# Sixteen expert tiles moved into the drain of the attention stage, with their own tables and buffers

## The edit

`FILL` names the places of the drain (step, quarter) at which tiles 0 to 15 are worked on; `PLAN_A` and `PLAN_B` those at which VectorE does the steps of two tables. The first table counts only the full tiles that the groups routed so far (0 to 10) have filled; the second covers the remaining 53 tiles. The first 16 tiles have 16 row buffers and 16 result buffers (laid over buffers of earlier stages), load their `w1` straight from DRAM, and use banks 4 to 7 of PSUM, one bank for the turned tile and one for the second product. Gamma is applied by ScalarE at the eviction of the turned tile in both phases. GpSimd's 16 stores of the first phase stand behind its last scatter. The second phase has eight result buffers in place of four, and unrolls 16 tiles ahead of its loop in place of 8.

```diff
+NA = 16
+NB = NX - NA
+        FILL = {(NG + 2, 0): (0,), (NG + 2, 1): (1,), (NG + 2, 3): (2, 3), (NG + 3, 1): (4,), (NG + 3, 2): (5,),
+                (NG + 3, 3): (6, 7), (NG + 4, 2): (8,), (NG + 4, 3): tuple(range(9, NA))}
+        PLAN_A = {(NG, 0): range(1, 6), (NG, 2): range(6, 10), (NG, 3): range(10, 14), (NG + 1, 0): range(14, 19)}
+        PLAN_B = {9: range(1, 6), 10: range(6, 11), 11: range(11, 16), 12: range(16, 21)}
...
 def _(sp):
+            sp.wait_ge(s_tab, ROWS_A)
+            for k in range(4):
+                sp.wait_ge(c_scat[k], 16 * T * (3 if k < 3 else 2))
+            sp.wait_ge(c_res, NW)
+            def load_w1(i):
+                e = sp.value_load(ti[0:1, 1, i:i + 1], min_val=0, max_val=E - 1)
+                sp.dma_start(w1x[:, i % NW, :], w1[bass.ds(e, 1)].rearrange("o p h -> (o p) h")).then_inc(p_w1[i], 16)
+            for i in range(NA):
+                r = sp.value_load(ti[0:1, 0, i:i + 1], min_val=0, max_val=E * REGION - P)
+                sp.dma_start(er_a[:, i, :], rows[bass.ds(r, P), :]).then_inc(p_in[i], 16)
+                if i < NW:
+                    load_w1(i)
+            for i in range(NW, NA):
+                sp.wait_ge(e_f1, i - NW + 1)
+                load_w1(i)
+            sp.wait_ge(s_tab, TABLE_A + 1)
...
 def _(pool):
+            for i in range(NA):
+                store(i, Step(i, i))
             tiles3(pool, store, 0)
...
 def _(act):
+                    nc.scalar.activation(ext[:, on.k(1), :], src[:, 0:P], ACT.Copy, scale=cols[:, 2:3]).then_inc(e_xt, 1)
+                    filled(body3, u, t)
...
 def _(pe):
+                if isinstance(i, int) and i == 1:
+                    pe.wait_ge(b_pt, T * NG)
+                    pe.wait_ge(b_sub, T * NG)
+                    pe.wait_ge(s_wexp, 32 * E)
+                    pe.wait_ge(s_tab, ROWS_A)
...
+                    if on.first(1):
+                        dst = bank[6]
+                        need(pe, e_xt, i - 1)
...
+                    if on.first(2):
+                        w1i = w1x[:, (i - 2) % NW, :]
+                        pe.wait_ge(p_w1[i - 2], 16)
...
+                    if on.first(3):
+                        dst = bank[7]
+                        need(pe, e_o, i - 3)
...
+                    filled(body3, u, t)
...
 def _(dve):
+                if on(4):
+                    need(dve, e_f2, i - 3)
+                    if on.first(4):
+                        r, o, src = er_a[:, i - 4, :], eo_a[:, i - 4, :], bank[7]
...
+                if on(0):
+                    if on.first(0):
+                        r = er_a[:, i, :]
+                        dve.wait_ge(p_in[i], 16)
...
+                    if not on.first(0):
+                        e = dve.value_load(ti[0:1, 1, bass.ds(i, 1)], min_val=0, max_val=E - 1)
+                        need(dve, e_f1, i - 1)
+                        v_.tensor_copy(w1c[:, on.k(0), :], w1_sb[:, bass.ds(e, 1), :].rearrange("p o h -> p (o h)")
+                                       ).then_inc(e_w1, 1)
...
+                        for n in PLAN_A.get((u, t), ()):
+                            table_a(n)
+                        for i in FILL.get((u, t), ()):
+                            body3(i, Step(i, i))
+                            for n in PLAN_B.get(i, ()):
+                                table_b(n)
```

More of the change, by code:

```diff
@@ L52 @@
 CB = 3 * T * H
-C_END = C_TILE + NX * E
+C_END = C_TILE + NB * E
 def constants():
@@ L68, in constants @@
     c[:, C_HALF:C_HALF + 16] = -0.5
-    c[:, C_TILE:C_END] = np.repeat(np.arange(NX), E)
+    c[:, C_TILE:C_END] = np.repeat(np.arange(NB), E)
     i = np.zeros((P, NT + 1), np.int32)
@@ L103, in build @@
         sel_bf = sb("sel_bf", [P, P], BF16)
-        w_raw = sb("w_raw", [P, TOK, D])
-        w_sc = sb("w_sc", [P, TOK, D])
+        tok_area = sb("tok_area", [P, NA * ROWW])
+        w_raw = tok_area[:, 0:TOK * D].rearrange("p (j d) -> p j d", j=TOK)
+        w_sc = tok_area[:, TOK * D:2 * TOK * D].rearrange("p (j d) -> p j d", j=TOK)
+        xt = tok_area[:, 2 * TOK * D:2 * TOK * D + 2 * TOK * P].rearrange("p (k c) -> p k c", k=2)
+        er_a = tok_area[:, :].rearrange("p (i d) -> p i d", i=NA)
         cols = sb("cols", [P, 4 + H])
@@ L132, in build @@
         nm1 = sb("nm1", [P, 2, T * TOK])
-        xt = sb("xt", [P, 2, TOK * P])
         x_flat = xs[:, :, :, :].rearrange("p a j e -> p (a j e)")
@@ L140, in build @@
         nm2 = sb("nm2", [P, 2, T])
-        xn = sb("xn", [P, 2, T, D])
-        xnt = sb("xnt", [P, 2, T * P])
+        xn_area = sb("xn_area", [P, NA * D])
+        xn = xn_area[:, 0:2 * T * D].rearrange("p (k t d) -> p k t d", k=2, t=T)
+        xnt = xn_area[:, 2 * T * D:2 * T * D + 2 * T * P].rearrange("p (k c) -> p k c", k=2)
+        eo_a = xn_area[:, :].rearrange("p (i d) -> p i d", i=NA)
         qt = sb("qt", [P, 2, T * P])
@@ L167, in build @@
         pos = sb("pos", [P, 4, T], I32)
[L169 to L173, removed]
+        te = sb("te", [1, 13, E + 5])
+        tei = sb("tei", [1, 3, E], I32)
+        tga = sb("tga", [1, 2, NA, E])
+        tg = x_flat[0:1, 0:2 * NB * E].rearrange("p (a i e) -> p a i e", a=2, e=E)
+        tn = sb("tn", [1, 4, NB])
         ti = sb("ti", [1, 2, NX], I32)
         pad = sb("pad", [P, ROWW])
-        er = sb("er", [P, 8, ROWW])
+        er_b = sb("er_b", [P, 8, ROWW])
         ex = sb("ex", [P, 2, D])
         ext = sb("ext", [P, 2, P])
+        NW = 12
+        w1x = tok_out[:, :, :].rearrange("p t d -> p (t d)")[:, 0:NW * HID].rearrange("p (i h) -> p i h", i=NW)
         w1c = x_flat[:, 2048:2048 + 2 * HID].rearrange("p (k h) -> p k h", k=2)
         hidt = x_flat[:, 3072:3072 + 2 * HID].rearrange("p (k c t) -> p k c t", k=2, c=HC)
-        eo = sb("eo", [P, 4, D])
+        eo_b = sb("eo_b", [P, 8, D])
         s_cst = sem("s_cst"); s_wtok = sem("s_wtok"); s_watt = sem("s_watt"); s_wexp = sem("s_wexp")
@@ L205, in build @@
         s_tab = sem("s_tab"); s_pad = sem("s_pad"); s_padr = sem("s_padr")
+        p_in = [sem(f"p_in{i}") for i in range(NA)]
+        p_out = sem("p_out")
+        p_w1 = [sem(f"p_w1{i}") for i in range(NA)]
         e_in = [sem(f"e_in{i}") for i in range(8)]
@@ L208, in build @@
         e_ht = sem("e_ht"); e_f2 = sem("e_f2"); e_o = sem("e_o")
-        e_out = [sem(f"e_out{i}") for i in range(4)]
+        e_out = [sem(f"e_out{i}") for i in range(8)]
         x_t = x.rearrange("a (s j) e -> (a s) (j e)", j=TOK)
@@ L234, in build @@
         V_SET = 3
-        TABLES = 20
+        ROWS_A = 15
+        TABLE_A = 18
+        TABLES = TABLE_A + 20
         SET_UP = 12
@@ L265, in __call__, with first, turn, filled @@
                 return not isinstance(self.i, int) or 0 <= self.i - s < NX
+            def first(self, s):
+                return isinstance(self.i, int) and self.i - s < NA
             def k(self, s, ways=2):
                 return (self.c - s) % ways
+            def turn(self, s):
+                if isinstance(self.i, int):
+                    return 16 * ((self.i - s - NA) // 8 + 1)
+                return (self.i - (NA + 16 + self.c)) * 2 + 16 * ((16 + self.c - s) // 8 + 1)
+        def filled(body, u, t):
+            if isinstance(u, int):
+                for i in FILL.get((u, t), ()):
+                    body(i, Step(i, i))
         def tiles3(eng, body, lag):
-            for i in range(8):
+            for i in range(NA, NA + 16):
                 body(i, Step(i, i))
-            turns = (NX - 8) // 8
+            turns = (NB - 16) // 8
             with eng.Fori(0, turns) as turn:
                 for c in range(8):
-                    body(turn * 8 + (8 + c), Step(turn, c))
-            for i in range(8 + 8 * turns, NX + lag):
-                body(i, Step(i, i % 8))
+                    body(turn * 8 + (NA + 16 + c), Step(turn * 8 + (NA + 16 + c), c))
+            for i in range(NA + 16 + 8 * turns, NX + lag):
+                body(i, Step(i, i))
         @block.sync
@@ L307, in _ @@
                 sp.dma_start(rows[E * REGION + i * P:E * REGION + (i + 1) * P, :], pad[:, :]).then_inc(s_pad, 16)
-            sp.wait_ge(s_tab, 1)
+            sp.wait_ge(s_tab, ROWS_A)
[14 more added lines that the diff above has]
+            sp.wait_ge(s_tab, TABLE_A + 1)
             for e in range(E):
-                r = sp.value_load(tei[0:1, 0, e:e + 1], min_val=0, max_val=E * REGION - P)
+                r = sp.value_load(tei[0:1, 1, e:e + 1], min_val=0, max_val=E * REGION - P)
                 sp.dma_start(rows[bass.ds(r, P), :], pad[:, :]).then_inc(s_pad, 16)
@@ L320, in load_rows @@
                 r = sp.value_load(ti[0:1, 0, bass.ds(i, 1)], min_val=0, max_val=E * REGION + SPARE * P - P)
-                if not (isinstance(i, int) and i < 8):
+                if not (isinstance(i, int) and i < NA + 8):
                     sp.wait_ge(e_o, i - 7)
-                    sp.wait_ge(e_out[on.k(0, 4)], stored(i - 8, on.k(0, 4)))
```

(204 more changed lines are left out.)

2 lines of the change are left out of this document (removed).

## The computation

```python
h = gelu(layernorm(x) grouped by 4 @ W + b)                  # 8192 tokens of 128
h = h + attention(layernorm(h))                              # 8 mixed heads, blocks of 64 tokens
xn = layernorm(h)
raw = xn @ w_gating                                          # 6 experts
gate1 = top1 / (top1 + top2 + 1e-9); idx1 = argmax(softmax(raw))
y = gelu((layernorm(xn of the token) * gamma) @ w1[idx1]) @ w2[idx1]   # 128 -> 512 -> 128
out = h + gate1 * y
```

## The kernel as it stood

| | us |
|---|---|
| median of 3 runs (lowest, highest) | 586.14 (583.46, 587.6) |
| profiled execution, its own time | 584.49 |
| its span in the profile | 582.4 |
| PE busy (share of the span) | 491.1 (84%) |
| DVE busy | 401.3 (69%) |
| ACT busy | 345.0 (59%) |
| POOL busy | 359.2 (62%) |

### Its profile

The page is one execution under the profiler, slowest core; times in us unless marked ns, Lnnn a source line. Parts: engine busy times, 40 slices in busy tenths (PEclk is TensorE's granted clock), DMA queues, the critical chain, the costliest instruction groups (busy, mean ns, idle before and its releaser), DMA issues.

```text
span 582.4 us, 15720 instructions
## 1 busy us (share of the span) xinstructions
PE 491.1 (84%) x4183; PEld 374.8 (64%) x4184; DVE 401.3 (69%) x1397; ACT 345.0 (59%) x773; POOL 359.2 (62%) x606
## 2 busy tenths in 40 slices
PE   2789999968999999899878899986139999999992
PEld 1689999843555545555535555545039999999992
DVE  6778889526777889888878888797724555554550
ACT  1779999967766677676666666653014444444440
POOL 5667888733335677777767777777723454544553
PEclk9999999988999999999999999998559999999997
DMA  9446667300000000000000000001121222222220
GB/s 329 146 133 178 170 178 238 110 1 2 1 2 2 6 16 20 21 20 12 18 13 19 19 14 14 20 16 35 51 66 47 62 67 67 67 62 69 67 58 16
DMA packets 30323, 35.66 MB, mean 61 GB/s; under 512 B 5040, under 2 KB 18994, under 8 KB 30274
## 3 DMA queue, kind: packets, MB, share of 16 engines
q1 hardware_dynamic: 25344, 26.28, 15.8%
q0 software_dynamic: 4256, 8.53, 4.5%
q10 hardware_dynamic: 674, 0.27, 0.2%
HBM read 25.73 MB, written 9.66 MB: 61 GB/s over the span
## 4 chain that ended last, share of the span: by engine, by line
PE 51%; DVE 15%; POOL 12%; issue 11%; ACT 6%; DMA 3%; DVEq 1%; SPq 0%; POOLq 0%; ACTq 0%
PE bank L854 10%; PE bank L861 9%; PE bank L736 5%; PE bank L664 5%; POOL rs L368 4%; POOL rows L388 3%; DVE xs L1030 3%; PE bank L807 3%; PE bank L677 3%; PE bank L794 3%; PE bank L753 2%; PE bank L764 2%; DVE mx L1059 2%; PE bank L808 2%; PE bank L718 2%
## 5 line engine op out<-in xcount | busy, mean ns | idle before, releaser
L483 POOL DMA_INDIRECT out<-eo,er x69 | 68.0, 985 | 79.6 <-DVE eo L1179 76.6
L388 POOL DMA_INDIRECT rows<-row,pos x64 | 67.2, 1051 | 24.1 <-issue 23.2
L1172 DVE TENSOR_SCALAR xs<-w_sb,cols 128x512 f32 x69 | 34.2, 495 | 61.0 <-PE bank L854 59.6
L854 PE MATMUL bank<-ext,xs 128*128 128x128 f32 x552 | 75.7, 281 | 0.0
L861 PE MATMUL bank<-w_sb,xs 128*128 x552 | 73.9, 278 | 0.0
L736 PE MATMUL bank<-xs,qt 128*64 128x512 f32 x256 | 69.9, 624 | 3.7 <-DVE xs L1030 3.3
L1059 DVE TENSOR_REDUCE mx<-bank 128x8 f32<-128x512 f32 x64 | 43.9, 686 | 38.1 <-PE bank L739 35.2
L854 PEld LDWEIGHTS bank<-ext,xs 128*128 128x128 f32 x552 | 68.9, 196 | 1.3 <-issue 1.3
L664 PE MATMUL bank<-w_sc,xt 128*128 128x128 f32 x512 | 69.6, 279 | 0.0
L861 PEld LDWEIGHTS bank<-w_sb,xs 128*128 128x128 f32 x552 | 68.0, 194 | 0.1
L633 ACT ACTIVATE xs<-bank 128x512 f32<-128x512 f32 x69 | 41.2, 597 | 45.2 <-PE bank L854 44.2
(11 more groups left out here) (163 smaller groups left out, 1011.1 us busy)
## 6 DMA issues: line engine op xcount, KB each, us to landing
xs<-in_x SPq DMA_DIRECT2D x64, 256.0 KB, 2.8
er<-rows SPq DMA_DIRECT2D x69, 66.0 KB, 1.8
w_sb<-in_w SPq DMA_DIRECT2D x12, 256.0 KB, 4.9
out<-eo,er POOLq DMA_INDIRECT x69
rows<-row,pos POOLq DMA_INDIRECT x64, 2.4
rows<-pad SPq DMA_DIRECT2D x12, 66.0 KB, 3.1
cst<-in_cf SPq DMA_DIRECT2D x1, 493.0 KB, 4.9
w_att_sb<-in_w_att SPq DMA_DIRECT2D x1, 330.0 KB, 7.2
```

What stands on the lines that cost most here:

```text
L388: nc.gpsimd.indirect_dma_start(out=rows[:, :], out_offset=bass.IndirectOffsetOnAxis(ap=pos[:, k, t:t + 1], axis=0), in_=row[:, k, t, 0:ROW ...
L483: nc.gpsimd.indirect_dma_start(out=out, out_offset=bass.IndirectOffsetOnAxis(ap=token, axis=0), in_=eo[:, on.k(0, 4), :], in_offset=None, ...
L854: ins = mm(bank[2 + on.k(2)][:, c * P:(c + 1) * P], w1c[:, on.k(2), c * P:(c + 1) * P], ext[:, on.k(2), :], start=True, stop=True, skip_gr ...
```

## Timing with the edit

Faster: a run takes 3.6% less time than it did.

The changed kernel takes 564.55 us (median of four runs, 563.93 to 565.5) against 586.02 us for the kernel before in the same comparison (583.46 to 587.6): ratio 0.9639, 95% interval 0.9601 to 0.9677, so 21.5 us less. The profiled execution took 564.0 us, its span 562.2 us.

A forecast was written before the change was run, and what follows sets the result against it. TensorE was taken to bound the steady stage. From about 400, 30.2 + 8 + 6 us put the seventeenth tile at 444 instead of 464.9, 21 us earlier; less 1 for stores, 20 gained: 566 us, range 557 to 577.

The forecast's parts named there:

- The main cause: Attention drain: 16 of 69 tiles move into TensorE's hole, 16 x 1.89 = 30.2 us of work moved, none removed.
- The limit: Steady expert stage: TensorE is the limit, busy 54.30 of 55.00 us at full clock, one tile per 1.89 us.
- The lead at the seventeenth tile: First product of the seventeenth tile: near 464.9 in the kernel before, 444 after the change, 21 us earlier.
- the start: In the drain: after the change TensorE can take tiles from about 400.
- The rest of the sum: From about 400 to 444: 30.2 us of tiles, some 8 of drain products, 6 for cold clock, table reloads, ordered waits.
- What was counted as nothing: Expert stage: taking VectorE's scaling of the weights away frees an engine that does not bind, counted as nothing.
- the 1 us taken off for the stores: GpSimd's queue of first-phase stores: 1 us taken off the 21 us lead, leaving 20 us gained.
- The stores: GpSimd: 16 stores queue behind the last scatter, 20.5 us, until about 447; eight second-phase buffers should just cover this.
- The way to lose: Drain: tile waits keep TensorE at half clock and hold up routing, ending near 469, about 590 us; slower given 0.06.

## Looking back

### Why the prediction was right, and where it was not

The forecast was 566 us (557 to 577), 20 us gained; measured were 564.55 us and 21.5 us gained. The main cause is the one forecast: 16 tiles of TensorE's work now lie where TensorE stood idle during the attention stage's drain and while the last rows were scattered and padded. With the same 16 tiles behind the drain instead of nine of them threaded through it, the kernel took 572.99 us; with the first phase left out and all else of the change kept, 581.02 us; the kernel before took 584.22 us beside them. By the ratios to the kernel before (0.9946, 0.9802, 0.9639), on 584.22 us, 3.2 us come from what rides along, 8.4 us from having the first phase at all, and 9.5 us from threading it through the drain; together 21.1 us, against 21.5 in the change's own comparison. Each of the three is uncertain by 1 to 2.4 us, since the change was timed in another comparison than the rest; by the times as they stand, threading brings 572.99 - 564.55 = 8.4 us.

Point by point:

- *The limit.* Forecast: TensorE is the limit of the steady stage, and a tile takes 1.89 us. Right: it stayed at 1.89 to 1.90 us in every kernel timed.
- *The lead at the seventeenth tile.* Forecast 464.9 - 444 = 20.9 us; measured 467.0 - 448.6 = 18.4 us. The kernel before was 2.1 us slower there than reckoned, because its first tiles hesitate at the loop's entry and turns; the changed one was 4.6 us later.
- *The term that was mis-sized: the start.* The sum let TensorE take tiles "from about 400", where the drain's last but one output product starts in the kernel before (400.17), and had no term for a drain that comes later. After the change that product starts at 405.19, 5.0 us later, and the first tile's first product at 410.27. Of the 5.0 us, 1.6 were there before the first table began (0.6 to 2.7 in the traces of the four kernels with these tables; why was not looked for). 3.1 arose in the step in which VectorE does 13 of the 18 pieces of the first table, the one for the first 16 tiles: 17.94 us from one output product to the next instead of 14.83; the rest came after it. In all four kernels with that table the step takes 17.9 to 19.0 us, in the two without it 14.83. TensorE waits 2.63 us for VectorE there instead of 1.03, and then works at a granted clock of 0.50 from 391 to 393. So a brief cold clock did come, in a place where the sum did not look for it.
- *The rest of the sum:* 30.2 us of tiles, 8 of the drain's own products and 6 "for a cold clock, reloads of ScalarE's table and waits in order", 44.2 us together. From the drain's product at 405.19 to the seventeenth tile it was 43.4 us, so the three were right as a sum, but not singly. The drain's products take about 4.2 us, by an estimate from their rows, which leaves some 9.0 us for the rest. The cold start that the kernel before shows at its first tiles (0.50, products of 1.92 us) is gone: the granted clock is 1.00 in every stretch from 395 to 530 us. Of the five table loads of 1.28 us, four went when the routing's last two exponentials were made plain copies (which leaves their function out), and the kernel took 564.57 us against 564.55, with the same distances between the tiles. What did cost were the waits in order. The 16 tiles take 38.3 us where 16 x 1.89 is 30.2: VectorE and TensorE do the drain's steps between the tiles, and the single bank for the second product makes TensorE wait 2.35 us in one place behind VectorE's routing.
- *What was counted as nothing.* The forecast: taking the scaling of the weights away from VectorE frees an engine that does not bind. For the scaling that may hold, but with it rode a new order of VectorE's steps, more buffers and fewer loop turns, and together they are worth 3.2 us. So it is partly luck that the forecast came within 1.5 us: the lead was put 2.5 us too high, some 2 us (20.6 - 18.4 at the last tile) were not counted in the second phase, and the 1 us taken off for the stores was not needed.
- *The stores.* Forecast: they queue behind the last scatter until about 447, and eight result buffers just cover it. The 16 stores were out at 455, because the last scatter came 7.6 us later, and the second phase's queued behind them until about 460. The buffers did cover it: the 25th tile's first product follows the 24th's after 1.90 us, and TensorE works 69.95 of the 70 us from 460 on.
- *The way to lose.* TensorE at the half clock and a held-up routing, about 590 us. The half clock did not come at the tiles. The routing was held up: the last scatter follows the drain's output product after 28.0 us instead of 25.4. But TensorE had tiles to work on meanwhile, and the delay did not reach the end. A kernel with only eight tiles in the first phase shows that the danger is real: TensorE then waits 8.54 us for the second table, comes back at the half clock (0.59 in the mean of the next 12 us), and the kernel takes 575.51 us.

On the clock, the Trainium skill, "TensorE: Matmul & The Clock Gate", section "Part 1: The HAM clock gate", says of TensorE that "the default state is throttled, and activity releases the throttle". The traces agree: 0.50 where it worked 0.28 us of 12, 1.00 where the same stretch held 9.10 us.

On the table loads, the Trainium skill, "ScalarE: Activation LUTs", section "What ACT_TABLE_LOAD costs", gives 1283 ns for the load and 2.66 us for a whole switch. The trace's 1.28 us for the load agrees. The 2.66 us for the switch it does not bear out: from the end of the Gelu ahead of a load (416.98) to the start of the exponential behind it (418.29) it is 1.31 us.

```profile
416.38 0.60 ACT L623 ACTIVATE xs<-bank 128x512 f32<-128x512 f32 x1 [0.53 <-PE bank L795]
416.99 1.28 ACT L669 ACT_TABLE_LOAD   x1
418.29 0.23 ACT L669 ACTIVATE ze<-zx 128x28 f32<-128x28 f32 x1
```

By the page four switches would be an estimated 10.6 us of ScalarE. By the trace they are 5.2 us, and without them the kernel took 564.57 us against 564.55, so they do not show in the time.

### What to carry to other kernels

Work that is moved into a hole must come early enough to keep the engine going and be enough to last until the next stage's inputs are there; eight tiles were too few, and 16 behind the hole were too late. The steps that prepare the work cost time too: here a small table on VectorE, an engine with little slack in that stage, made the whole drain 3.1 us later, and the forecast had no term for it. Price such a move at two marks, where the moved work starts and where the next stage takes over, and look in between for the in-order waits that the threading makes: which engine does an old step ahead of the new one, and which single buffer then holds the limiting engine. A long operation on an engine with slack, like a table load, is no cost until the trace shows someone waiting for it.

### What was not expected of the hardware

Two of the first table's small VectorE steps took seven to eight times as long as their like, both in code that runs once. Timeline of VectorE after the change:

```profile
374.61 1.17 DVE L1112 CAST tei<-te 1x6 int32<-1x6 f32 x1
...
376.00 0.16 DVE L1116 CAST te<-tei 1x6 f32<-1x6 int32 x1
...
386.63 1.22 DVE L1120 TENSOR_TENSOR te<-te 1x6 f32<-1x6 f32 x1
387.88 0.15 DVE L1122 TENSOR_TENSOR te<-te 1x6 f32<-1x6 f32 x1
```

The second stands in the chain of waits (386.71, 1.15 us). The same two steps took 1.17 to 1.18 and 1.22 us in the three runs that hold these tables (16 tiles behind the drain, eight tiles, no change of table), so it is no accident of one execution. Why they are slow was not found out.

The scale by a column in ScalarE's eviction of the turned tile made it dearer, 367 ns instead of 277 in the mean, and it cost no time that shows: from 460 to 530 ScalarE waits 34.5 us for TensorE, which works 69.95 of the 70 us.
